# GpSimd instructions of 256 columns and sums of squares in four column tiles, in the recurrent layers of a two-block network

## What was changed

POOL's three tap sums (128 partitions by 2 x 253 to 255 columns) become six of one sequence each. Its addition to y becomes two of 256 columns, and its product with silu(z) four of 256 columns in place of one of 1024. The sums of squares were eight matmuls with the squares as weights and one column of ones moving. Now 32 columns of ones are the weights and the squares move, 128 columns at a time, each chunk into its own 32 partitions of the bank. ACT copies this 128x128 tile to SBUF, and a further matmul against every 32nd column of the identity brings the sums back to one column per chunk, tokens on partitions. That adds one turn on the bank PM and one ACT instruction per unit.

```diff
--- before.py
+++ after.py
@@ -177,6 +177,7 @@
     eb = [sb(f"eb{i}", [P, 4, CHUNK]) for i in range(EBUFS)]
     yts = [sb(f"yt{p}", [P, 2, UNIT]) for p in range(2)]
     gsq = wmods[:, 0:2 * UNIT].rearrange("p (q t) -> p q t", q=2)
+    ssr = wmods[:, 2 * UNIT:2 * UNIT + P]
     ms2 = sb("ms2", [P, UC])
     rs2 = sb("rs2", [P, UC])
 
@@ -227,7 +228,7 @@
             claim(TURN_A, kind, m)
         for kind, m in (("S", n), ("E", n), ("inter", n), ("out", n - 1), ("G", n + 1)):
             claim(TURN_G, kind, m)
-        for kind, m in (("dt", n + 2), ("ssq", n - 1), ("cum", n + 2), ("cT", n + 2)):
+        for kind, m in (("dt", n + 2), ("ssq", n - 1), ("sst", n - 1), ("cum", n + 2), ("cT", n + 2)):
             claim(TURN_M, kind, m)
 
     def turn_a(kind, m):
@@ -448,7 +449,8 @@
             acc = cv[3][:].rearrange("p (b t) -> p b t", b=2)
             for s in (1, 2, 3):
                 t = prod[s - 1][:].rearrange("p (b t) -> p b t", b=2)
-                ins = nc.gpsimd.tensor_tensor(acc[:, :, s:], acc[:, :, s:], t[:, :, :SEQ - s], ALU.add)
+                for b in range(2):
+                    ins = nc.gpsimd.tensor_tensor(acc[:, b, s:], acc[:, b, s:], t[:, b, :SEQ - s], ALU.add)
                 if s < 3:
                     ch.link(ins)
                 else:
@@ -461,12 +463,18 @@
             yt = yts[n % 2]
             g.wait_ge(s_yt, n + 1)
             odd = yt[:].rearrange("p q (b i t) -> p q b i t", b=2, i=2)[:, :, :, 1, :]
-            nc.gpsimd.tensor_tensor(odd, odd, yi[:].rearrange("p b q t -> p q b t"), ALU.add).then_inc(s_yo, 1)
+            for q in range(2):
+                ins = nc.gpsimd.tensor_tensor(odd[:, q], odd[:, q], yi[:, :, q, :], ALU.add)
+            ins.then_inc(s_yo, 1)
             g.wait_ge(s_yo, n + 1)
             for kind in ("z0", "z1"):
                 _, _, free, t = turn_a(kind, n)
                 g.wait_ge(free, t + 1)
-            nc.gpsimd.tensor_tensor(yt[:], yt[:], sz[n % 2][:], ALU.mult).then_inc(s_g, 1)
+            for q in range(2):
+                for b in range(2):
+                    own = slice(b * SEQ, (b + 1) * SEQ)
+                    ins = nc.gpsimd.tensor_tensor(yt[:, q, own], yt[:, q, own], sz[n % 2][:, q, own], ALU.mult)
+            ins.then_inc(s_g, 1)
 
         def root2(n):
 
@@ -752,12 +760,19 @@
                 return
             pe.wait_ge(s_gsq, n + 1)
             need(pe, pm_r, TURN_M["ssq", n])
-            for c in range(UC):
-                cs = slice(c * P, (c + 1) * P)
-                for q in range(2):
-                    ins = pe.matmul(PM[:, c:c + 1], gsq[:, q, cs], ones[:, 0:1],
+            for q in range(2):
+                for c in range(UC):
+                    ins = pe.matmul(PM[32 * c:32 * c + 32, 0:P], ones[:, 0:32], gsq[:, q, c * P:(c + 1) * P],
                                     start=(q == 0), stop=(q == 1))
             ins.then_inc(pm_w, 1)
+
+        def sumturn(n):
+
+            if not there(n):
+                return
+            pe.wait_ge(pm_r, TURN_M["ssq", n] + 1)
+            need(pe, pm_r, TURN_M["sst", n])
+            pe.matmul(PM[:, 0:UC], ssr, ident[:, 0:P:32], start=True, stop=True).then_inc(pm_w, 1)
 
         pe.wait_ge(s_par, 1)
         for n in range(FIRST, STEPS + 1):
@@ -778,6 +793,7 @@
             y(8 * n + 3)
             sumsq(n - 1)
             zproj(n + 1, 1)
+            sumturn(n - 1)
             outp(n - 1)
             xturn(n + 1, 0)
             cum(n + 2)
@@ -985,6 +1001,14 @@
             need(act, pm_r, TURN_M["ssq", n - 1] + 1 if n >= 1 else 0)
             nc.scalar.activation(gsq, yts[n % 2][:], ACT.Square).then_inc(s_gsq, 1)
 
+        def sums_copy(n):
+
+            if not there(n):
+                return
+            act.wait_ge(pm_w, TURN_M["ssq", n] + 1)
+            need(act, pm_w, TURN_M["sst", n - 1] + 1 if n >= 1 else 0)
+            nc.scalar.activation(ssr, PM[:, 0:P], ACT.Identity).then_inc(pm_r, 1)
+
         for n in range(FIRST, STEPS + 1):
             tap(n + 1, 1)
             Scopy(n)
@@ -996,6 +1020,7 @@
             E(8 * n + 5)
             square(n - 1)
             E(8 * n + 6)
+            sums_copy(n - 1)
             silu(n + 1, 3)
             zsilu(n + 1, 0)
             silu(n + 1, 0)
@@ -1218,7 +1243,7 @@
 
             if not there(n):
                 return
-            v.wait_ge(pm_w, TURN_M["ssq", n] + 1)
+            v.wait_ge(pm_w, TURN_M["sst", n] + 1)
             V.tensor_scalar(ms2[:], PM[:, 0:UC], 1.0 / DI, EPS, ALU.mult, ALU.add).then_inc(s_ms2, 1)
             v.wait_ge(s_ms2, n + 1)
             v.sem_inc(pm_r, 1)
```

## What the kernel has to compute

```python
def _mamba2_layer(h, Wi, cw, cb, dtb, Alog, Dh, gw, Wo):
    zxbcdt = h @ Wi
    z, xBC, dt = jnp.split(zxbcdt, [D_INNER, D_INNER + CONV_DIM], axis=-1)
    xp = jnp.pad(xBC, ((0, 0), (D_CONV - 1, 0), (0, 0)))
    conv = cb + sum((xp[:, k:k + L, :] * cw[:, k] for k in range(D_CONV)))
    xBC = jax.nn.silu(conv)
    xs, Bm, Cm = jnp.split(xBC, [D_INNER, D_INNER + D_STATE], axis=-1)
    ...
    def step(hs, inp):
        dA_t, dtx_t, B_t, C_t = inp
        hs = hs * dA_t[:, :, None, None] + dtx_t[..., None] * B_t[:, None, None, :]
        y = jnp.einsum('bhpn,bn->bhp', hs, C_t)
        return (hs, y)
    ...
    y = ys.swapaxes(0, 1) + Dh[None, None, :, None] * xs
    y = y.reshape(B, L, D_INNER)
    y = _rmsnorm(y * jax.nn.silu(z), gw)
    return y @ Wo
for l in range(N_LAYER):
    h = h + _mamba2_layer(_rmsnorm(h, block_norm_w[l]), ...)
```

## The kernel as it stood

| | before |
|---|---|
| median of 3 runs | 887.39 us (886.55 to 889.39) |
| profiled execution | 888.93 us, span 887.2 us |
| PE busy | 717.6 us, 81% of the span |
| PE weight loads | 459.9 us, 52% |
| DVE busy | 626.5 us, 71% |
| ACT busy | 477.3 us, 54% |
| POOL busy | 297.0 us, 33% |
| from 30 to 480 us: DVE, PE, ACT, POOL busy | 390.9, 364.6, 316.9, 219.3 us of 450 |
| one round, 304.5 to 329.4 us: DVE, PE, ACT, POOL | 22.5, 22.1, 19.4, 11.6 us of 24.9 |

### One profiled run, no edit

How to read it: one execution, slowest core, us unless ns; L and a number is a source line. 1 busy time by engine, 2 the same in 40 slices (tenths; PEclk the granted TensorE clock), 3 DMA queues, 4 the chain that set the end, 5 groups by cost and what they waited for, 6 DMA issues and landing times. The chain is left out here.

```text
span 887.2 us, 15545 instructions
## 1 busy us (share of the span) xinstructions
PE 717.6 (81%) x5399; PEld 459.9 (52%) x5445; DVE 626.5 (71%) x1504; ACT 477.3 (54%) x937; POOL 297.0 (33%) x295
## 2 busy tenths in 40 slices
PE   3279778888888888888773679998889898888887
PEld 3146455555555565555553455655445555545545
DVE  1766999999999989999886446564456666735455
ACT  2158688777777788877540322222356565542321
POOL 2427674444555544444433710022403030004000
PEclk8569899999999999999786989999699999996999
DMA  5301020000010000000000053300000000000322
GB/s 134 144 2 27 8 47 17 6 2 3 17 29 9 2 2 2 3 2 3 2 1 1 23 171 98 95 1 0 1 1 2 1 1 3 1 1 2 97 60 86
DMA packets 33335, 24.54 MB, mean 28 GB/s; under 512 B 17469, under 2 KB 25178, under 8 KB 33258
## 3 DMA queue, kind: packets, MB, share of 16 engines
q1 hardware_dynamic: 30746, 22.75, 9.0%
q10 hardware_dynamic: 2512, 0.79, 0.4%
HBM read 19.73 MB, written 1.31 MB: 24 GB/s over the span
## 5 line engine op out<-in xcount | busy, mean ns | idle before, releaser
L593 PE MATMUL bank<-hnT,wi_all 128*128 128x512 f32 x192 | 108.9, 680 | 19.0 <-DVE cv L1161 7.5
L2103 DVE TENSOR_REDUCE mx<-bank 128x2 f32<-128x512 f32 x128 | 83.7, 686 | 56.8 <-PE bank L1963 56.8
L1161 DVE SCALAR_TENSOR_TENSOR cv<-bank,par,cv 128x510 f32<-128x510 f32 x144 | 107.2, 744 | 22.6 <-ACT cv L892 19.2
L1191 DVE SCALAR_TENSOR_TENSOR eb<-eb,Gs 128x512 f32<-128x512 f32 x128 | 117.8, 933 | 2.9 <-DVE ms L1222 0.7
L2056 ACT ACTIVATE Pt<-bank 128x512 f32<-128x512 f32 x128 | 69.5, 595 | 52.5 <-PE bank L1977 52.5
L1963 PE MATMUL bank<-km,q 32*128 32x256 f32 x512 | 77.6, 419 | 21.0 <-ACT Pt L2056 14.0
L1571 ACT ACTIVATE f_sg<-bank 128x512 f32<-128x512 f32 x56 | 33.5, 598 | 98.3 <-PE bank L1499 94.9
L977 ACT ACTIVATE eb<-bank 128x512 f32<-128x512 f32 x128 | 72.8, 596 | 15.2 <-PE bank L731 14.7
L1657 DVE TENSOR_TENSOR f_it<-f_sg,bank 128x512 f32<-128x512 f32 x56 | 38.4, 685 | 58.3 <-PE bank L1499 46.8
L1508 PEld LDWEIGHTS bank<-moe_down,f_it 128*128 128x128 f32 x448 | 58.6, 197 | 36.2 <-DVE f_it L1663 20.8
L1977 PE MATMUL bank<-qm,km 32*128 32x256 f32 x512 | 73.8, 404 | 0.9 <-ACT Pt L2056 0.9
(11 more groups left out here) (235 smaller groups left out, 1517.1 us busy)
## 6 DMA issues: line engine op xcount, KB each, us to landing
f_cb<-f_rows SPq DMA_DIRECT2D x64, 128.0 KB, 3.0
f_cb<-f_rows SPq DMA_DIRECT2D x64, 64.0 KB, 2.0
cdiag<-negsel SPq DMA_DIRECT2D x8, 256.0 KB, 2.6
cdiag<-cTs SPq DMA_DIRECT2D x128, 3.0 KB
wi_all<-in_W_in SPq DMA_DIRECT2D x1, 1164.0 KB, 10.3
x_tok<-in_x SPq DMA_DIRECT2D x4, 256.0 KB, 15.1
out_x<-x_tok SPq DMA_DIRECT2D x4, 256.0 KB, 2.4
wo_all<-in_W_out SPq DMA_DIRECT2D x1, 512.0 KB, 8.4
```

What stands on the lines that cost most here:

```text
L593: pe.matmul(bk[:], wi_all[:, layer(m), off:off + P], hnT[m % 2][:], start=True, stop=True).then_inc(w, 1)
L1161: ins = V.scalar_tensor_tensor(acc[:, :, s:], src[:, :, :SEQ - s], par[:, layer(m), j:j + 1], acc[:, :, s:], ALU.mult, ALU.add)
L1191: V.scalar_tensor_tensor(e[:], e[:], 1.0, Gs[n % 2][:, i // 2, None, :].to_broadcast([P, 4, CHUNK]), ALU.min, ALU.mult).then_inc(s_M, 1)
L2103: V.tensor_reduce(mx[s][:, :, col], PN[H % NB][:].rearrange("p (c t) -> p c t", c=2), AX.X, ALU.max).then_inc(n_r[H % NB], 1)
```

## Measured

The kernel now needs 0.63% more time.

| | before | after |
|---|---|---|
| median of 8 runs | 888.70 us (885.88 to 892.24) | 894.31 us (892.56 to 897.37) |
| ratio after / before | | 1.0063, 95% interval 1.004 to 1.0086 |
| span of the profiled execution | 887.2 us | 891.0 us |

The kernel became 0.6% slower. The forecast was 878 us.

The account below looks back on a forecast made before the run. It took the cycle from DVE to ACT and back to bound the kernel: -1.3 us (DVE's waits) + 0.9 (copy) = -0.4, about -0.6 per unit with PE's saving, times 16: -10 us, likeliest 878 us, range 866 to 890.

Parts of the forecast that it names:

- this cost: ACT's new copy of the sums: its wait for PE and 0.3 us copy start the table load about 0.9 us later.
- the gain set against it: DVE's step at L1106, which ACT waits for, comes about 1.6 us sooner; 1.3 us counted on the cycle.
- shorter GpSimd instructions shorten DVE's waits: DVE's early M products: with pieces of about 0.6 us, the first waits 0.1 instead of 0.65, the second 0.2 instead of 1.3.
- counted 0.3 us for this: Give-back from 1.6 to 1.3 us, as remaining GpSimd pieces fall among L1106 and the next two DVE products.
- the alternation as the way to lose: GpSimd pieces alternate with DVE products; DVE regains 0.4 us, ACT pays 0.9: +0.5 us per unit, 895 us; slower: 0.14.
- the sooner step of DVE brings the rest of the cycle forward: DVE-ACT cycle: L1106 about 1.6 us sooner, counted as 1.3 us off the cycle.
- a forecast of -0.6 us: Net per unit: -1.3 plus 0.9 is -0.4 us, about -0.6 with PE's saving met at a few ACT waits.
- PE's saving: Sums of squares on PE: 1.3 us less, not on the path, but met at a few waits of ACT.

## Afterwards

### Why the prediction was wrong

The prediction was 878 us, faster; the kernel takes 894.3 us, 0.6% more than before (ratio 1.0063, interval 1.004 to 1.0086).

**The main cause is the copy of the sums on ACT, with its wait for PE, in a chain without slack.** The column-tiled sums need one more ACT instruction, a 128x128 copy out of PSUM, and a matmul that turns them. The whole change without copy and turn, which leaves the factors to be made from sums of other tokens, took 881.46 us, 0.7% under the kernel before (0.9909 to 0.9951); with them it is 0.6% over. A round is the distance from DVE's first convolution tap of one unit to that of the next; eleven were read in each profile, and those without a stretch of half clock are called undisturbed. They took 24.25 us without copy and turn, 24.79 to 24.84 with them, 24.49 before. The column tiles with copy and turn and nothing else took 895.09 us and 25.10 us per round; without copy and turn 883.83 us and 24.50 us. In each pair ACT's table load stands 0.56 to 0.64 us later behind its square. The prediction saw this cost and put it at 0.9 us; it is less, but real. Copy and turn were only left out together; that the time goes to the copy and its wait for PE is read from ACT's rows.

**In half of the undisturbed rounds the loss comes another way.** In four of eight ACT's square waits for GpSimd's product and the copy then makes ACT late. In the other four the square does not wait, the table load stands 11.35 us after the first tap as before the change, and it is DVE that is late: its waits for GpSimd's pieces add up to 2.29 us (1.95 before), its residual comes 0.34 us later and ACT idles 0.28 us for it. In such a round the copy is not what closes. None of the eleven rounds without copy and turn was of this kind, so leaving the copy out removed both losses, and the runs do not say how much of the whole belongs to each. The halves of the change do not add up either: the GpSimd pieces alone took 893.59 us against 888.86, the column tiles with copy and turn alone 895.09, both together 894.31 against 888.70.

**What failed is the gain set against it, 1.3 us per round.** Two halves of that step were wrong.

- *That shorter GpSimd instructions shorten DVE's waits by 1.3 us.* For the larger part they divide them. Before, DVE's first M product of a round stood 0.65 us behind GpSimd and the second 1.30 us behind one 2.35 us GpSimd product (1.98 against 0.68 us undisturbed). In three of the four undisturbed rounds of the whole change in which the square waits, the first still stands 0.47 us (the prediction had 0.1), the second 0.39 us, the small step behind it 0.31 us and the next two products together 0.54 us: 1.71 us in all against 1.95. In the fourth of these rounds it is 1.04 us, and 2.29 us in the rounds in which the square does not wait. With the pieces of the product alone the kernel took 888.68 us against 888.21, no difference. The prediction had counted 0.3 us for this. It also named the alternation as the way to lose, with 895 us. That this number is close is partly luck: it set 0.4 us regained against 0.9 us for the copy, and 0.21 and 0.55 us were measured.
- *That the sooner step of DVE brings the rest of the cycle forward.* GpSimd was taken to be off the path, without a term in the sum. After the change its tap sums take 4.5 us in place of 3.6, and its product, four pieces of at least 0.72 us each with DVE's instructions between them, 4.24 us in place of 2.35. The product ends 9.56 us after the first tap (9.00 in the other kind of round), 7.13 before, and ACT's square, which had waited for DVE's step alone, now waits for it in half of the undisturbed rounds. Of the 0.77 us by which ACT is let go sooner, 0.21 us reach the square. With the GpSimd pieces alone DVE let ACT go 1.45 us sooner in nine of eleven rounds and 0.77 us in two, and the square started 9.60 us after the tap in all of them.

So the sum of such a round is -0.77 (DVE's step) + 0.56 (the square waits for GpSimd) + 0.55 (copy and its wait) - 0.05 (the rest) = +0.29 us, against a forecast of -0.6 us. In the other kind it is the 0.34 us by which DVE's residual is later.

**PE's saving was rightly judged to be off the cycle, and then wrongly given 0.2 us.** PE's sums went from 1.95 to 0.64 us, and with nothing else changed a round took 24.50 us against 24.49. It is worth something only where the clock falls: the kernel with column tiles and no copy took 883.83 us against 888.86, 0.4% less, and 3.3 of the 6.9 us between the two profiled executions lie in one late round whose one-column sums took 3.58 us at half clock before.

**The pieces alone are slower than their rounds say.** With the pieces alone an undisturbed round is 0.22 us shorter than before, yet the kernel took 893.59 us, 0.5% more. Six of eleven rounds in its profile had 3.4 us of half clock, against two before, and took 24.93 to 25.35 us. The mean granted clock was 0.907 in the median of its 9 runs and 0.937 in that of 19 runs of the kernel before on that chip. The same pieces with column-tiled sums (and no copy) had one such round and took 881.46 us. In the whole change three rounds had one. With the pieces alone PE idles 0.96 us for the square in nine rounds, and all six stretches are in these nine, beginning 12.3 to 13.9 us after the first tap, behind the one-column sums; before the change and with the whole of it they begin 5.6 to 6.4 us after the tap. With column tiles and no copy PE idled as long in two rounds, and the clock did not fall in either. With only the tap sums and the addition split it did not idle there at all, and the clock fell for 10.2 us at a time. That the idle time in front of the long one-column sums is what lets the clock fall was not tried by itself and stays a reading.

**The round that was read was a disturbed one.** It took 24.95 us, with 3.4 us of half clock in it; undisturbed ones take 24.49. The order of its waits was the same, so this did not turn the forecast.

### What to carry to other kernels

Before pricing an engine's shorter wait, follow the engine that is split as well: its chain gets longer by the cost of each piece and by the turns it gives the other, and whoever waits for its last piece may become the next limit. An instruction added to an engine that works without a gap in the closing cycle costs its whole length plus its wait (0.28 and 0.28 us here), however short the work that it saves on another engine; an engine with idle time may be the better place for it, which was not tried here. Read the length of a round from several rounds, set aside those in which the granted clock falls, and look whether the rest all close in the same way: here rounds of equal length closed in two.

### What the runs showed of the hardware

- DVE's M products, which read and write SBUF, and GpSimd's instructions exclude each other instruction by instruction. M products that meet no GpSimd instruction take 0.68 us; one that met a 2.35 us product took 1.98 us, and one that met the first of four pieces 1.03 to 1.07 us, with the next instructions delayed in turn. DVE's taps, which read a PSUM bank, took 0.75 us beside a running GpSimd instruction and without one. The Trainium skill (SBUF — State Buffer, section "SBUF: two separate sides") calls the port pair that the two share an exclusive lock that is held for a whole instruction, and not a division of bandwidth. The traces agree for the M products, and add that the turn went back and forth (a piece of the product took 1.17 us in the median, waits included). What DVE waited in a round depended on the order: 1.04 us in most rounds with the pieces alone, mostly 1.71 or 2.29 us with the whole change, 1.95 us with the undivided instructions.
- A GpSimd tensor_tensor of 256 columns takes 0.72 us at the least for the product and 0.63 us for the tap sums; the undivided ones took 2.35 us for 1024 and 1.08 us for about 510 columns. Four pieces cost 0.53 us more than one instruction, two pieces of a tap sum about 0.17.
- With small shifts between the engines the granted clock can fall to half far more often: 3 stretches of 10.2 us in eleven rounds when only the tap sums and the addition were split, 911.31 us, 2.5% more than before, though its undisturbed rounds were only 0.19 us longer. In one such round the sums and the projection behind them took 3.6 us each in place of 1.95.
- Sixteen matmul instructions of 128 moving columns, spread over four column tiles, took 0.62 to 0.64 us; the sixteen of one column took 1.95 us.
